# A Mamba scan and expert kernel: a third working bank, a new hand-written schedule, and a scatter product that walks channels outermost

## The chip, the core and the metric

The kernel runs on one core of a Trainium2 chip. The core has a matrix engine (PE; its weight loads are the rows PEld), a vector engine (DVE), a scalar engine (ACT), GpSimd (POOL) and a queue for transfers (SP), which run side by side and meet at semaphores. Matrix products land in PSUM, of which this kernel uses eight banks of 512 float32 per partition; everything else lives in SBUF. The metric is device time in microseconds of one execution, as the median of several runs.

## The reference

Input `x` is 8 rows x 1024 steps x 128 channels. Two Mamba blocks read it, one forwards and one backwards; a gate mixes them; a normalised mixture of experts follows. What matters here is the Mamba block:

```python
xz = x @ W_in + b_in
xp, z = xz[..., :Di], xz[..., Di:]                # Di = 256
xp = silu(causal_dw_conv(xp, conv_w, conv_b))
dt, Bm, Cm = split(xp @ W_xproj)                  # N = 16 states per channel
delta = softplus(dt @ W_dt + b_dt)
dA = exp(delta[..., None] * A)
dBx = delta[..., None] * Bm[:, :, None, :] * xp[..., None]
h = dAt * h + dBxt                                # lax.scan over the 1024 steps
y = einsum('bdn,bn->bd', h, ct) + xp * Dp
y = y * silu(z)
return res + y @ W_out + b_out
```

and after it `(gate * value + (1 - gate) * fwd + (1 - gate) * bwd) / 2`, with `gate` and `value` from products with `[fwd, bwd]`.

## The kernel before

**Units, groups, slots.** A row has four units (two directions x two chunks of 512 steps, `unit_of`). In a unit the 256 channels x 16 states are 4096 recurrences, scanned as 32 groups of 128 partitions; one group is one scan of 512 steps on the vector engine (`scan`, L887). A slot is the place in the program of one group's scan: 32 slots a unit, 128 a row, 1024 in all. Every engine's program is written out by hand in a function `step(b, s, ...)`, called once for each slot. In it `unit(rel)` is true in the slot that lies `rel` slots from the start of a unit (`unit(-20)` is slot 12 of the unit before), `whole(rel)` the same for a row. So a number in `step` decides behind which scan an instruction stands. Rows 1 to 6 are a hardware loop with the same body.

**What a scan needs.** `da` = exp(delta*A) is made by ACT two slots ahead (`decay`, four buffers). The scan's second input is a PSUM bank of `bb`: PE turns `uB` into it two slots ahead (`turn_back`, four 128x128 transposes, L1082), and waits for the bank, which the scan `DEEP` = 4 slots earlier must have read. `uB` is the product of the turned u = delta*xp (`uT`) with B: for each round of 8 groups and each of four 128-step blocks, 4 products of 256 elements, three on ACT (L655) and `TD` = 1 on the vector engine (`times_b`, L871). These 16 products a unit stand in slots 0 to 3 of each round of 8, each behind that slot's scan.

**What follows a scan.** After each odd slot POOL multiplies two scan results by C in place (`two_groups`, L471; in units 0 and 2 of a row it first saves the two last states, L467). PE sums four groups over their states (`reduce`, L1099, at slots `LAG` + 3 + 4m = 7, 11, ...), and only then may the scan eight slots later overwrite `hs` (`HRING` = 8): scans 0, 4, 8, ... of a unit wait for it.

**What is made for the units to come.** `W` is two PSUM banks through which all other products go, one after another: the convolution as four shifted products (`product_x`), z, `dbl`, the turned B (`turn_b`), delta, the turned u, the output product (`product_out`, taken out by `take_out`, L676), the gate and value products, and the turns of whole rows. Softplus is exp, one, ln, back on ACT (`softplus_exp`, `softplus_one`, `softplus_ln`, `softplus_back`), the residue on POOL (`softplus_residue`, L444) and two sums and more on the vector engine (L855, L860). `bb` (4), `Y` (2) and `W` (2) are the eight banks.

The experts' part follows when the last row is done.

## Time and profile before

| | |
|---|---|
| median of 3 runs | 2792.52 us (2785.96 to 2795.89) |
| the profiled execution | 2794.86 us |
| its span, first to last instruction | 2793.1 us |
| first scan starts, last scan ends | 73.49 us, 2172.18 us |
| slots in that stretch | 1024 |
| vector engine busy in it | 1856.63 us |

The profile is of one execution. A row of a view that groups instructions gives line, engine, operation, what is written and read, the count, then busy time, the mean of one in ns, and the idle time of the engine just before such instructions with what ended it. A timeline row gives the start, the time taken, and in brackets the idle time before.

### The profile page before, as it was taken

To read this page: it belongs to the slowest core of one execution; us is meant where nothing else is said; L and a number is where in the kernel's file an instruction comes from. 1 tells how busy PE (TensorE), PEld (TensorE's weight loads), DVE (VectorE), ACT (ScalarE), POOL (GpSimd) and SP (SyncE) were. 2 spreads that over 40 slices of the span, in tenths; PEclk is the share of its full clock that TensorE was granted. 3 is DMA by queue.
4 is the path that set the end of the run, shared out by engine and by line. 5 is a ranking of instruction groups with operands and counts; after the bars stand their busy time and mean duration, and the time that the engine had idled before them with its cause. 6 is when DMAs were issued, how large, how long until landed. Compare 5 with 4: busy or idle time off the path is not lost. (4 is left out here: it accounts for less than half of the span.)

```text
span 2793.1 us, 41175 instructions
## 1 busy us (share of the span) xinstructions
PE 2040.5 (73%) x10777; PEld 1215.8 (44%) x10777; DVE 2213.1 (79%) x3360; ACT 2071.8 (74%) x4136; POOL 1876.1 (67%) x1436
## 2 busy tenths in 40 slices
PE   4777787778777877887787778777877524999930
PEld 2433443344344433443344444343444323999920
DVE  3888898989898989898988898888899554555753
ACT  4988898889888988888798889888987111566621
POOL 1677677767776776777677767766777355654776
PEclk8888999888998998899889989988897655999965
DMA  7322222222222222232222222222222335777832
GB/s 247 79 59 54 54 65 62 54 62 69 62 57 63 62 61 65 64 75 66 65 65 62 54 62 62 64 54 61 58 66 56 94 119 187 245 250 238 272 97 64
DMA packets 157573, 256.74 MB, mean 92 GB/s; under 512 B 24348, under 2 KB 66520, under 8 KB 157016
## 3 DMA queue, kind: packets, MB, share of 16 engines
q1 hardware_dynamic: 148888, 225.11, 29.1%
q0 software_dynamic: 8192, 16.79, 2.1%
q10 hardware_dynamic: 256, 12.06, 1.3%
q8 instruction: 101, 1.65, 0.3%
q14 instruction: 136, 1.11, 0.1%
HBM read 199.33 MB, written 66.60 MB: 95 GB/s over the span
## 5 line engine op out<-in xcount | busy, mean ns | idle before, releaser
L471 POOL TENSOR_TENSOR hs<-hs,Crep 128x1024 f32<-128x1024 f32 x512 | 1216.3, 2379 | 240.4 <-DVE hs L887 214.6
L1082 PEld LDWEIGHTS bb<-ident,uB 128*128 128x128 f32 x4096 | 521.5, 154 | 675.1 <-issue 379.6
L668 ACT ACTIVATE da<-Drep,negA 128x512 f32<-128x512 f32 x1024 | 731.4, 714 | 108.2 <-DVE hs L887 101.6
L1082 PE MATMUL bb<-ident,uB 128*128 128x128 f32 x4096 | 694.7, 303 | 109.5 <-DVE hs L887 97.2
L887 DVE TENSOR_TENSOR_SCAN hs<-da,bb 128x512 f32<-128x512 f32 x512 | 610.0, 1207 | 134.2 <-PE Y L1099 90.9
L887 DVE TENSOR_TENSOR_SCAN hs<-da,carry,bb 128x512 f32<-128x512 f32 x512 | 641.2, 1267 | 83.4 <-PE Y L1099 65.7
L655 ACT ACTIVATE uB<-uT,BT 128x256 f32<-128x256 f32 x1536 | 688.1, 497 | 0.0
L871 DVE TENSOR_SCALAR uB<-uT,BT 128x256 f32<-128x256 f32 x512 | 356.5, 697 | 3.1 <-ACT uT L645 3.1
L1099 PE MATMUL Y<-hs,red 128*32 128x512 f32 x2048 | 309.3, 660 | 12.2 <-POOL hs L471 11.8
L1027 PE MATMUL W<-x2T,Wk 128*128 128x512 f32 x512 | 259.2, 612 | 5.7 <-DVE Wk L828 5.0
L1039 PE MATMUL W<-x2T,Wz 128*128 128x512 f32 x128 | 98.2, 861 | 173.9 <-ACT fbT L676 173.9
L444 POOL TENSOR_TENSOR w1p<-ex,w1p 128x512 f32<-128x512 f32 x64 | 95.8, 1497 | 183.5 <-ACT w1p L633 183.5
L1898 PEld LDWEIGHTS Ob<-wbuf,hT 128*128 128x128 f32 x1472 | 192.0, 191 | 16.1 <-ACT hT L1576 0.2
L1898 PE MATMUL Ob<-wbuf,hT 128*128 128x128 f32 x1472 | 193.4, 274 | 0.0
L467 POOL COPY carry<-hs 128x2 f32<-128x2 f32 x256 | 47.6, 186 | 208.2 <-DVE hs L887 208.1
L1888 PE MATMUL Hb<-xhi,w1s 128*128 128x512 f32 x368 | 160.8, 438 | 0.0
L1478 POOL DMA_INDIRECT xg_scratch<-xln,slot x128 | 128.5, 1004 | 43.4 <-issue 36.0
L1045 PE MATMUL W<-xp,Wdbc 128*96 128x512 f32 x128 | 90.7, 799 | 90.5 <-DVE xp L843 90.5
L1504 POOL DMA_INDIRECT ya<-yg_scratch,slot x128 | 128.9, 1007 | 36.9 <-issue 36.9
L1570 ACT ACTIVATE xhi<-Tx 128x512 fp32r<-128x512 f32 x46 | 27.5, 599 | 125.6 <-PE Tx L1874 122.8
L1757 DVE TENSOR_TENSOR Ob<-Ob,wbuf 128x512 f32<-128x512 f32 x46 | 32.1, 698 | 108.8 <-PE Ob L1898 108.8
L1576 ACT ACTIVATE hT<-Hb,wbuf 128x512 f32<-128x512 f32 x184 | 116.3, 683 | 0.0
(192 smaller groups left out, 2876.1 us busy)
## 6 DMA issues: line engine op xcount, KB each, us to landing
Drep<-delta_scratch SPq DMA_DIRECT2D x256, 256.0 KB, 4.6
Crep<-c_scratch SPq DMA_DIRECT2D x512, 64.0 KB, 2.1
w1s<-w1tab_scratch SPq DMA_DIRECT2D x46, 512.0 KB, 4.0
wbuf<-wtab_scratch SPq DMA_DIRECT2D x46, 450.0 KB, 4.7
delta_scratch<-lg SPq DMA_DIRECT2D x64, 256.0 KB, 2.0
xtile<-xg_scratch SPq DMA_DIRECT2D x46, 256.0 KB, 3.0
yg_scratch<-ytile SPq DMA_DIRECT2D x46, 256.0 KB, 2.3
xn<-in_L_attn_x SPq DMA_DIRECT2D x8, 512.0 KB, 6.9
```

Source lines behind the costliest of these rows:

```text
L471: nc.gpsimd.tensor_tensor(h, h, Crep[:, r:r + 1, :].to_broadcast([P, 2, CH]), ALU.mult) \
L655: nc.scalar.activation(uB[:, r % 2, t, :, 32 * n:32 * n + 32], uT[:, u % 2, t, :].rearrange("p (g c) -> p g c", c=32), ACT.Copy, scale=BT[ ...
L668: nc.scalar.activation(da[:, s % DEEP, :], Drep[:, k, :], ACT.Exp, scale=negA[:, at:at + 1]) \
L871: nc.vector.tensor_scalar(uB[:, r % 2, t, :, 32 * n:32 * n + 32], uT[:, u % 2, t, :].rearrange("p (g c) -> p g c", c=32), BT[:, u % 2, t, ...
L887: nc.vector.tensor_tensor_scan(directed(hs[:, s % HRING, :], d), directed(da[:, s % DEEP, :], d), directed(bb[:, s % DEEP, :], d), initial ...
L1027: product = nc.tensor.matmul(W[:, half, :], Wk[:, d, k, P * half:P * half + P], x2T[:, at:at + CH], start=(k == 0), stop=(k == TAPS - 1))
L1082: last = nc.tensor.transpose(bb[:, s % DEEP, P * t:P * t + P], uB[:, r % 2, t, k, :], ident[:, :])
L1099: last = nc.tensor.matmul(Y[32 * q:32 * q + 32, half, :], red[:, :], hs[:, s % HRING, :], start=False, stop=(r == ROUNDS - 1), skip_group_ ...
L1478: nc.gpsimd.indirect_dma_start(out=xg[b], out_offset=bass.IndirectOffsetOnAxis(slot[:, b, k, t:t + 1], 0), in_=xln[:, b, t, :], in_offset= ...
L1504: nc.gpsimd.indirect_dma_start(out=ya[:, c % NF, k, j, :], out_offset=None, in_=yg[b], in_offset=bass.IndirectOffsetOnAxis(slot[:, b, k, t ...
L1888: last = nc.tensor.matmul(Hb[:, n % HB, :], w, xx[:, g % 2, :], start=(m == 0), stop=(m == 2))
L1898: last = nc.tensor.matmul(Ob[:, q, j, :], hT[:, n % HB, P * j:P * j + P], wbuf[:, k, E_W2 + DM * f:E_W2 + DM * f + DM], start=(f == 0 and ...
```

## The change

The two `W` banks get a helper: `bb` has three banks instead of four, and the eighth bank is a tile `V` of its own. B's turn, the output product, gate, value and both row turns go through `V` (a row turn in two halves now), and the waits that kept `W` apart for them are gone. `LAG` is 3, so a group sum stands one slot earlier, and it is now the first thing in PE's slot. Nearly every number in the five `step` functions moves by one to a few slots. ACT's two additions of softplus (`softplus_one`, `softplus_back`) are one POOL instruction over 128x1024 elements. The sum of the directions has its own tile `ts`. `times_b` of the vector engine writes the same values to the same places, but its access patterns run over 32 channels outermost and over 8 blocks innermost: neighbouring elements are now 512 bytes apart in `uB` and 128 bytes apart in `uT`, where they were adjacent before.

```diff
-LAG = 4
+LAG = 3
+SHIFT = GROUPS + 9
+B_BUFFER = [(s + SLOTS) % 3 if s < SHIFT else s % 3 for s in range(SLOTS)]
+
+def b_buffer(s):
+    own = B_BUFFER[s]
+    return own, max(e for e in range(s - 6, s) if B_BUFFER[e % SLOTS] == own)
...
-    bb = pb("bb", [P, DEEP, CH])
+    bb = pb("bb", [P, 3, CH])
+    V = pb("V", [P, CH])
...
@@ POOL @@
+        def softplus_back(b, u):
+            pool.wait_ge(exp_ready.sem, exp_ready.at(b, u + 1))
+            pool.wait_ge(delta_ready.sem, delta_ready.at(b, NH * u))
+            nc.gpsimd.tensor_scalar(w1p[:, :, :], ex[:, :, :], 1.0, -1.0, ALU.add, ALU.add).then_inc(back_ready.sem, 1)
@@ ACT @@
-            nc.scalar.activation(w1p[:, :, :], ex[:, :, :], ACT.Identity, bias=ones[:, 0:1]).then_inc(onep_ready.sem, 1)
...
-            nc.scalar.activation(w1p[:, :, :], w1p[:, :, :], ACT.Identity, bias=ones[:, 1:2]).then_inc(back_ready.sem, 1)
@@ vector engine, times_b @@
-            nc.vector.tensor_scalar(uB[:, r % 2, t, :, 32 * n:32 * n + 32],
-                                    uT[:, u % 2, t, :].rearrange("p (g c) -> p g c", c=32),
+            nc.vector.tensor_scalar(uB[:, r % 2, t, :, 32 * n:32 * n + 32].rearrange("p g c -> p c g"),
+                                    uT[:, u % 2, t, :].rearrange("p (g c) -> p c g", c=32),
                                     BT[:, u % 2, t, 4 * r + n:4 * r + n + 1], None, ALU.mult).then_inc(ubd_ready.sem, 1)
@@ PE @@
         def product_z(b, u, half):
...
-            if half == 1:
-                pe.wait_ge(fb_ready.sem, fb_ready.at(b, u - 1))
...
-            pe.wait_ge(h_ready.sem, h_ready.at(b, s - DEEP + 1))
+            own, before = b_buffer(s)
+            pe.wait_ge(h_ready.sem, h_ready.at(b, before + 1))
...
@@ PE, step @@
+            for m in range(RSLOTS):
+                if at := unit(LAG + 3 + 4 * m):
+                    reduce(at[0], RSLOTS * at[1] + m)
             if at := slot(-2):
                 turn_back(*at)
             for half in range(NH):
                 if at := unit(3 + 4 * half):
                     skip(*at, half)
-            for m in range(RSLOTS):
-                if at := unit(LAG + 3 + 4 * m):
-                    reduce(at[0], RSLOTS * at[1] + m)
@@ vector engine, step @@
-                if at := unit(-34 + 3 * half):
+                if at := unit(-36 + 2 * half):
                     silu_x(*at, half)
...
-                    if at := unit(RSLOTS * r - 8 + i):
+                    if at := unit(RSLOTS * r - 9 + i):
```

On PE, at the turn from the first unit of row 0 to its second, the program before reads as follows (`bb<-ident,uB` x4 is the turn of one slot, `Wdbc` the product that waits for the vector engine's `silu_x`, `diagD` the skip product that opens `Y`, `red` the group sum, 32x512 x4):

```order
L1099 MATMUL Y<-hs,red 32x512 x4
L1082 MATMUL bb<-ident,uB 128x128 x4
L1045 MATMUL W<-xp,Wdbc 96x512
L1082 MATMUL bb<-ident,uB 128x128 x8
L1045 MATMUL W<-xp,Wdbc 96x512
L1082 MATMUL bb<-ident,uB 128x128 x4
L1089 MATMUL Y<-xp,diagD 128x512
L1099 MATMUL Y<-hs,red 32x512 x4
L1082 MATMUL bb<-ident,uB 128x128 x4
L1053 MATMUL W<-ident,dbl 128x16 x4
```

and now:

```order
L1097 MATMUL Y<-hs,red 32x512 x4
L1080 MATMUL bb<-ident,uB 128x128 x8
L1037 MATMUL W<-xp,Wdbc 96x512
L1080 MATMUL bb<-ident,uB 128x128 x8
L1037 MATMUL W<-xp,Wdbc 96x512
L1097 MATMUL Y<-hs,red 32x512 x4
L1080 MATMUL bb<-ident,uB 128x128 x8
L1087 MATMUL Y<-xp,diagD 128x512
L1080 MATMUL bb<-ident,uB 128x128 x8
L1060 MATMUL W<-dbl,Wdt 128x512
```

The group sum stood behind the second `Wdbc` product and the skip product; it now stands ahead of the skip product, a slot earlier.

On the vector engine, at the same place, before (`hs` is the scan, `uB` the product with B, `xp` is `silu_x`, `yg` is `gate_y`):

```order
L887 SCALAR_TENSOR_TENSOR hs<-da,bb 128x512
L836 TENSOR_TENSOR W<-W,edge 128x3
L887 SCALAR_TENSOR_TENSOR hs<-da,carry,bb 128x512
L871 TENSOR_SCALAR uB<-uT,BT 128x8x32
L887 SCALAR_TENSOR_TENSOR hs<-da,carry,bb 128x512
L871 TENSOR_SCALAR uB<-uT,BT 128x8x32
L896 TENSOR_TENSOR yg<-Y,sz 128x512
L843 SCALAR_TENSOR_TENSOR xp<-th,W 128x512
```

and now:

```order
L841 SCALAR_TENSOR_TENSOR xp<-th,W 128x512
L885 SCALAR_TENSOR_TENSOR hs<-da,bb 128x512
L869 TENSOR_SCALAR uB<-uT,BT 128x32x8
L885 SCALAR_TENSOR_TENSOR hs<-da,carry,bb 128x512
L869 TENSOR_SCALAR uB<-uT,BT 128x32x8
L894 TENSOR_TENSOR yg<-Y,sz 128x512
L885 SCALAR_TENSOR_TENSOR hs<-da,carry,bb 128x512
L869 TENSOR_SCALAR uB<-uT,BT 128x32x8
```

The products begin one slot earlier and have the shape 32x8 instead of 8x32; `silu_x` of the second half has moved from behind scan 1 to ahead of scan 31.

## Rows read from the trace of the kernel before

**Rows 1.** The page, part 1: busy us, share of the span, instructions.
```profile
PE 2040.5 (73%) x10777; PEld 1215.8 (44%) x10777; DVE 2213.1 (79%) x3360; ACT 2071.8 (74%) x4136; POOL 1876.1 (67%) x1436
```

**Rows 2.** Stretches: us; busy us of PE, PEld, DVE, ACT, POOL; granted clock.
```profile
73.49:2172.18 2098.69, 1624.78 (x8206) 857.02 (x8204) 1856.63 (x2139) 1812.81 (x3375) 1500.80 (x989) 0.89 0.25 62
...
922.00:1189.00 267.00, 208.34 (x1047) 109.97 (x1046) 235.71 (x276) 230.95 (x431) 190.64 (x128) 0.89 0.26 63
```

**Rows 3.** Groups by line and form, vector engine.
```profile
L887 DVE TENSOR_TENSOR_SCAN hs<-da,carry,bb 128x512 f32<-128x512 f32 x512 | 641.2, 1267 | 83.4 <-PE Y L1099 65.7 <-issue 16.0 <-ACT da L668 1.6
L887 DVE TENSOR_TENSOR_SCAN hs<-da,bb 128x512 f32<-128x512 f32 x512 | 610.0, 1207 | 134.2 <-PE Y L1099 90.9 <-issue 34.5 <-PE bb L1082 7.3
L871 DVE TENSOR_SCALAR uB<-uT,BT 128x256 f32<-128x256 f32 x512 | 356.5, 697 | 3.1 <-ACT uT L645 3.1
...
L855 DVE TENSOR_TENSOR lg<-lg,rl 128x1024 f32<-128x1024 f32 x32 | 39.1, 1223 | 26.9 <-ACT lg L640 26.9
```

**Rows 4.** Timeline of the vector engine, slots 4 and 8 to 13 of one unit.
```profile
1005.05 2.33 DVE L887 TENSOR_TENSOR_SCAN hs<-da,bb 128x512 f32<-128x512 f32 x2 [2.29 <-PE Y L1099]
...
1011.90 1.22 DVE L887 TENSOR_TENSOR_SCAN hs<-da,bb 128x512 f32<-128x512 f32 x1 [1.70 <-PE Y L1099]
1013.04 0.33 DVE L871 TENSOR_SCALAR uB<-uT,BT 128x256 f32<-128x256 f32 x1
...
1015.79 1.67 DVE L871 TENSOR_SCALAR uB<-uT,BT 128x256 f32<-128x256 f32 x1
...
1025.08 1.22 DVE L887 TENSOR_TENSOR_SCAN hs<-da,bb 128x512 f32<-128x512 f32 x1 [2.10 <-issue]
```

**Rows 5.** Timeline of PE ahead of the wait of slot 4.
```profile
999.85 1.33 PE L1045 MATMUL W<-xp,Wdbc 128*96 128x512 f32 x2 [3.99 <-DVE xp L843]
...
1003.68 1.20 PE L1099 MATMUL Y<-hs,red 128*32 128x512 f32 x8
```

**Rows 6.** Timeline of ACT ahead of scan 13 of that unit.
```profile
1021.90 1.13 ACT L633 ACTIVATE w1p<-w1p,ones 128x1024 f32<-128x1024 f32 x1
...
1024.28 0.71 ACT L668 ACTIVATE da<-Drep,negA 128x512 f32<-128x512 f32 x1
```

**Rows 7.** The product with B, first 400 us left out: ns min/median/max.
```profile
L871 DVE TENSOR_SCALAR uB<-uT,BT x427: 317/328/2407, 400.0 to 2156.8; 128x256 f32<-128x256 f32 x143
```

**Rows 8.** Timeline of POOL at the second product of rows 4.
```profile
1014.93 2.37 POOL L471 TENSOR_TENSOR hs<-hs,Crep 128x1024 f32<-128x1024 f32 x1
```

**Rows 9.** Groups by form, vector engine: adjacent elements, and elements at a distance.
```profile
L1734 DVE TENSOR_REDUCE w2mean<-wbuf 128x4 f32<-128x512 f32 x8 | 5.4, 681 | 0.0
...
L828 DVE TENSOR_TENSOR Wk<-hs 128x256 f32<-128x256 f32 x8 | 4.9, 616 | 0.3
...
L1710 DVE TENSOR_REDUCE posf<-pick 128x32 f32<-128x256 f32 x4 | 2.2, 584 | 0.0
...
L1722 DVE TENSOR_REDUCE b2mean<-b2all 128x8 f32<-128x1024 f32 x1 | 1.2, 1210 | 0.0
...
L826 DVE TENSOR_SCALAR hs<-hs,cols 128x512 f32<-128x512 f32 x2 | 1.0, 488 | 0.1
L1669 DVE TENSOR_TENSOR both<-pick 128x256 f32<-128x256 f32 x2 | 0.8, 425 | 0.1
...
L825 DVE TENSOR_SCALAR Wz<-hs,cols 128x256 f32<-128x256 f32 x2 | 0.7, 354 | 0.1
```

**Rows 10.** Groups by form, PE and ACT.
```profile
L1082 PE MATMUL bb<-ident,uB 128*128 128x128 f32 x4096 | 694.7, 303 | 109.5 <-DVE hs L887 97.2 <-ACT uB L655 7.0 <-issue 2.8
...
L1027 PE MATMUL W<-x2T,Wk 128*128 128x512 f32 x512 | 259.2, 612 | 5.7 <-DVE Wk L828 5.0
...
L1039 PE MATMUL W<-x2T,Wz 128*128 128x512 f32 x128 | 98.2, 861 | 173.9 <-ACT fbT L676 173.9
...
L633 ACT ACTIVATE w1p<-w1p,ones 128x1024 f32<-128x1024 f32 x32 | 36.2, 1133 | 0.0
```

**Rows 11.** Timeline of the vector engine, eight scans of the last unit.
```profile
2162.70 9.48 DVE L887 TENSOR_TENSOR_SCAN hs<-da,carry,bb 128x512 f32<-128x512 f32 x8 [0.86 <-PE Y L1099]
```

More of the change, by code:

```diff
@@ L379, in step @@
                     spread_delta(*at, half)
-                if at := unit(-18 + half):
+                if at := unit(-17 + half):
                     store_delta(*at, half)
@@ L499, in step @@
             for c in range(NCH):
-                if (row := whole(147 + GROUPS * c)) is not None:
+                if (row := whole(143 + GROUPS * c)) is not None:
                     sum_directions(row, c)
@@ L503, in step @@
                 rstds_in(row)
-            if (row := whole(223)) is not None:
+            if (row := whole(197)) is not None:
                 rstds_gated(row)
@@ L526, in _ @@
         act.wait_ge(made["a_made"].sem, 2)
-        nc.scalar.activation(halfbg[:, :], cols[:, C_BG:C_BG + 1], ACT.Copy).then_inc(sum_copied.sem, 1)
-        act.wait_ge(sum_copied.sem, 1)
+        nc.scalar.activation(halfbg[:, :], cols[:, C_BG:C_BG + 1], ACT.Copy).then_inc(made["a_made"].sem, 1)
+        act.wait_ge(made["a_made"].sem, 3)
         act.wait_ge(loaded.sem, LOADS)
@@ L726, in step @@
             if at := unit(-23):
-                softplus_one(*at)
                 softplus_ln(*at)
             if at := unit(-22):
-                softplus_back(*at)
-                gate_z(*at, 0)
-            if at := unit(43):
+                nc.scalar.preload_act_table_set("exp_and_others")
+            for half in range(NH):
+                if at := unit(-21 + half):
+                    gate_z(*at, half)
+                if at := unit(-14 + half):
+                    take_u(*at, half)
+            if at := unit(44):
                 take_out(*at)
-            if at := unit(-21):
-                nc.scalar.preload_act_table_set("exp_and_others")
             if at := unit(-19):
-                gate_z(*at, 1)
-            if at := unit(-18):
                 tanh_z(*at)
-            if at := unit(-15):
-                take_u(*at, 0)
-            if at := unit(-13):
-                take_u(*at, 1)
             for k in range(TILES // 2):
@@ L749, in step @@
             for c in range(NCH):
-                if (row := whole(150 + GROUPS * c)) is not None:
+                if (row := whole(144 + GROUPS * c)) is not None:
                     gate(row, c)
-            if (row := whole(-43)) is not None:
-                evacuate_x2(row)
-            if (row := whole(215)) is not None:
-                take_sum(row, after)
-        for s in range(FIRST, -40):
+                if (row := whole(-48 + 4 * c)) is not None:
+                    evacuate_x2(row, c)
+                if (row := whole(186 + 4 * c)) is not None:
+                    take_sum(row, c)
+            if (row := whole(228)) is not None:
+                act.wait_ge(x3_ready.sem, x3_ready.at(row, 1))
+        for s in range(FIRST, -42):
             step(0, s, False, True)
         act.wait_ge(made["prep_dve"].sem, PREP_DVE)
-        for s in range(-40, SLOTS):
+        for s in range(-42, SLOTS):
             step(0, s, False, True)
@@ L961, in step @@
             for c in range(NCH):
-                if (row := whole(151 + GROUPS * c)) is not None:
+                if (row := whole(149 + GROUPS * c)) is not None:
                     gated_sum(row, c)
@@ L972, in step @@
                 aggregate_in(row)
-            if (row := whole(222)) is not None:
+            if (row := whole(196)) is not None:
                 aggregate_gated(row)
-            if (row := whole(240)) is not None:
+            if (row := whole(211)) is not None:
                 make_x3(row)
@@ L1002, in _, with turn, turn_x2 @@
         last.then_inc(made["bias_mm"].sem, 1)
-        def turn(src, signal):
-            for t in range(TILES):
-                last = nc.tensor.transpose(W[:, t // 4, P * (t % 4):P * (t % 4) + P], src[:, t, :], ident[:, :])
+        def turn(src, c, signal):
+            for t in range(TILES // 2):
+                last = nc.tensor.transpose(V[:, P * t:P * t + P], src[:, TILES // 2 * c + t, :], ident[:, :])
             last.then_inc(signal.sem, 1)
-        def turn_x2(b):
-            pe.wait_ge(ut_ready.sem, ut_ready.at(b, 0))
-            pe.wait_ge(x2_ready.sem, x2_ready.at(b, TILES))
-            turn(tok, x2_turned)
+        def turn_x2(b, c):
+            pe.wait_ge(x2_ready.sem, x2_ready.at(b, TILES // 2 * (c + 1)))
+            if c == 0:
+                pe.wait_ge(fb_ready.sem, fb_ready.at(b, -2))
+            else:
+                pe.wait_ge(x2T_ready.sem, x2T_ready.at(b, c))
+            turn(tok, c, x2_turned)
         def product_x(b, u, half, k):
@@ L1183, in step @@
                 for k in range(2):
-                    if (row := whole(148 + GROUPS * c + k)) is not None:
+                    if (row := whole(143 + GROUPS * c + 4 * k)) is not None:
                         products_gated(row, c, k, inside)
-            if (row := whole(-44)) is not None:
-                turn_x2(row)
-            if (row := whole(214)) is not None:
-                turn_sum(row, inside, after)
+                if (row := whole(-49 + 4 * c)) is not None:
+                    turn_x2(row, c)
+                if (row := whole(185 + 4 * c)) is not None:
+                    turn_sum(row, c)
         pe.wait_ge(made["prep_dve"].sem, 4)
-        for s in range(FIRST, -40):
+        for s in range(FIRST, -42):
             step(0, s, False, True)
@@ L1195, in _ @@
         pe.wait_ge(made["half_made"].sem, 10)
-        for s in range(-40, SLOTS):
+        for s in range(-42, SLOTS):
             step(0, s, False, True)
```

206 lines of the change are left out of this document (91 added, 115 removed).

## The prediction

> **What bounds the kernel now.** I read the page first: no engine is full, the vector engine is nearest with 79% of the span [rows 1]. The Mamba part is 2098.7 of the 2793.1 us, and there it is busy 1856.6 us, 88%; ACT has 1812.8, PE 1624.8, POOL 1500.8 [rows 2]. A row of the loop takes about 267 us, so a unit of 32 slots takes 66.7 us: 58.9 busy, 7.8 idle on the vector engine [rows 2]. In the same way ACT stands at 57.7 a unit (230.95 / 4), POOL at 47.7 [rows 2]. So the question is what the vector engine does in its 58.9 us, and what it waits for in the 7.8.
>
> The waits stand in the groups by line: of 242.1 us idle in the stretch (2098.69 - 1856.63), 156.6 are ended by the group sum on PE (65.7 + 90.9), 50.5 by nothing visible ("issue"), 26.9 by ACT's logarithm, 7.3 by the turned bank [rows 2, 3]. The timeline shows where: scan 4 waits 2.29 us, scan 8 1.70, scan 13 2.10 [rows 4]. Behind the first stands PE's own queue: it waited 3.99 us for `silu_x`, and then had the `Wdbc` products, a turn, the skip product and the sums in a row, done at 1004.88 us (1003.68 + 1.20), and scan 4 began at 1005.05 [rows 4, 5]. Behind the third stands ACT: a softplus addition of 1.13 us starts 2.38 us ahead of the `da` that ends at 1024.99, with no idle time between, and the scan starts at 1025.08 [rows 4, 6].
>
> Inside the busy time one operation is odd. A product with B takes 328 ns in the median and 697 in the mean [rows 3, 7]. The long one of rows 4 runs from 1015.79 to 1017.46; POOL's multiply runs from 1014.93 to 1017.30 [rows 4, 8]. The product waits inside its own duration until POOL's instruction is through, and ends 0.16 us later. Over 512 products this is 356.5 - 512 x 0.328 = 188.6 us [rows 3, 7].
>
> **The change part by part.** The sum is made against the profiled execution, 2794.9 us, of which 1.8 lie around the span; it is 2.3 above the median of the runs.
>
> *The waits.* In the order of now the sum stands ahead of the skip product, and two slots lie between `silu_x` and the first `Wdbc` product; the queue of rows 5 is gone. The 173.9 us that PE waits for `take_out` [rows 10] go, since `V` takes that product; they were mostly hidden, so I count them at nothing: what hides them is that PE is two slots ahead. Two additions of 1.13 us a unit leave ACT (the second has its row, the first is like it) [rows 10]; one of them stands just ahead of the `da` of rows 6. I expect 85% of 156.6 + 50.5 + 26.9 = 234 us to go: -199. That leaves 43 us, 1.3 a unit.
>
> *Waits for POOL in their place.* Scans 0 and 8 waited just ahead of a product with B, and in that time POOL's multiply ran out; the product of 1013.04 took 0.33 us for this reason [rows 4]. Without the wait it is one of the long ones. In a round of products two of four stand behind an even scan, one scan (1.21 us) after POOL has begun its 2.37 us [rows 3, 8]. If every such product is as long as the one of rows 4, 256 x (1.67 - 0.33) = 343 us are waited, 154 more than now. The bounds are 0 and +154; I take a little over half, +83, as the moved `yg` and the softplus sums stand between some of them.
>
> *The walk.* The product has the same 256 elements. At adjacent ones the tensor-scalar form costs 134 ns for 256 more (488 - 354), 0.52 ns each, so two elements per step of 1.04 ns, where a reduction costs 1.03 ns each (681 for 512, 1210 for 1024) [rows 9]. What distance costs shows in two others: a reduction reading at 128 bytes takes 584 ns where 256 adjacent ones take 417 (681 - 256 x 1.033), 0.65 ns an element more; the taps product, one input at 16 bytes, takes 616 against 425, 0.75 more [rows 9]. No row has a write at a distance. If the product goes on with two elements per step, it makes 128 steps: bounds 0 (hidden) and 128 x (0.65 + 0.75) = 180 ns, if write and read add. I take 130: 512 x 0.13 = +67. I take it too that it goes on waiting for POOL, since operation, type, count and memories stay the same. The Trainium skill speaks for both (Vector Engine (DVE) Microarchitecture Reference, section 5.1): the mode that feeds one tensor through both ports asks for SBUF at both ends and an even outermost count, and 32 is as even as 8; nothing in it depends on the innermost step. No row here has that mode with a step. Section 5.2 of the same page, on runs of adjacent pairs, gives 1.98 ns against 1.054 when every operand hops at every element; taken per step, an estimate from that page would be 119 ns and +61 us in place of +67.
>
> *POOL's new instruction.* One tensor-scalar over 1024 elements, 32 times. No row has one of that size on POOL; the two-input multiply bounds it at 2.37 us from above [rows 8], zero from below; I take 2. POOL goes from 47.7 to at most 50.1 a unit and stays behind the vector engine. It begins after exp, not after two more additions, so the residue isn't later. Nothing on the path, but it can hold up one product or sum; that is in the +83.
>
> *The tail.* Gate and value now share `V`, so the value product waits for the gate's tanh over 512 elements, 0.71 us if it is like `da` [rows 6], and a hand-over, twice; and the last turn goes in two halves: +4.
>
> Sum: -199 + 83 + 67 + 4 = -45; 2794.9 - 45 = 2749.9, and with the 2.3 down to the median 2748 us.
>
> **The rivals.** *The product leaves the two-element mode* (18%). Its inner step is no longer one, and every fast row has adjacent elements [rows 9]. Then it would run at one element per step, without the wait for POOL if that comes with the mode. It would cost 0.328 + 0.133 for the rate, and up to 0.75 x 256 = 0.19 for the distance: about 0.61 us. That is -199 - 189 + 512 x 0.28 (143) + 4 = -241; but then ACT is at 55.5 of some 60 us a unit and waits come back, I add 57: 2610. Section 5.1 of the page named above, in the Trainium skill, speaks against it; no row tells.
>
> *The walk costs more* (12%). Both halves of the product may disturb each other, so that all 256 elements pay: 256 x 0.75 x 2 = 0.38 us. Then 512 x 0.38 = +197 in place of 67: 2878, slower. It decides from 0.22 us per product, since 0.13 + 45/512 eats the gain.
>
> *The third bank* (15%). PE may turn slot s + 2 only after scan s - 1, so it must be done within two scans; before it had three. Scans follow at 1.19 us in dense stretches (9.48 / 8) [rows 11]. In slots 22 to 25 PE has two convolution products each now, 2 x 0.61, beside a turn of four transposes that took 0.68 us on average (694.7 / 1024) [rows 10]: 1.9 us a slot against 1.19, 2.8 us late over four slots, less a lead of one to two scans. If 1.2 to 2 us a unit are waited for `bb`, that is 38 to 64 us more: 2786 to 2812, slower at the far end; it decides at 45/32 = 1.4 us a unit. For it speaks that the turns wait for scans already, 97.2 us; against it that the same 97.2 us show PE ahead of the scans most of the time [rows 10], and that `bb` held up the scans for 7.3 us in all [rows 3].
>
> *The gain is all given back* (10%): the waits for POOL rise by the full 154, and 2794.9 - 199 + 154 + 67 + 4 - 2.3 = 2819 at the edge; with a distance cost of 0.07 us it is 2788, no change.
>
> **How the numbers follow.** The forecast has 45%; alone it spans 2680 (no cost for distance, few new waits) to 2785. The range of all: 2610 less a little on one side, past 2808 towards 2878 on the other: 2600 to 2840, which leaves out most of the costly walk and the lower edge of the fast case. Faster by over 0.3% (about what a measurement of this kernel can tell, 8 us) takes most of the forecast and all of the first rival: 0.61. Within 0.3%: 0.12. Slower: 0.27.
>
> **What would show it.** In the profile after: waits of the scans for the group sum fall from 156.6 to under 50 us; the product's minimum goes from 317 to about 450 ns and its maximum stays near 2.4 us if it still waits for POOL; if its spread is gone and all are near 0.6, the first rival holds. The first scan to the last should take about 2050 us. The scans' waits for `bb` should stay under 40 us. ACT's busy time falls by 70 us, POOL's grows by 40 to 76. I am wrong if the distance cost or the bank is mis-sized by more than 0.09 us a product or 1.4 us a unit.

## The result: 1.3% slower, and where the time went

The changed kernel takes **2825.63 us** in the median of 4 runs (2818.39 to 2834.95), the kernel before 2789.24 on the same chip: a ratio of 1.0126, 95% interval 1.0093 to 1.0158. The forecast was 2748, faster. The profiled executions say the same: the span went from 2793.1 to 2828.8 us, +35.7.

The page of the changed kernel, part 1 (busy us, share, instructions), answers to [rows 1]:

```profile
PE 2113.6 (75%) x10777; PEld 1221.2 (43%) x10777; DVE 2341.9 (83%) x3360; ACT 2019.2 (71%) x4088; POOL 2015.8 (71%) x1468
```

The stretch from the first scan to the end of the last, with the columns of [rows 2]:

```profile
77.76:2206.64 2128.88, 1697.08 (x8200) 863.11 (x8198) 1983.51 (x2138) 1760.55 (x3325) 1637.72 (x1020) 0.90 0.25 61
```

The stretch grew by 30.2 us (2128.88 - 2098.69). In it the vector engine is 126.9 us **more** busy (1983.51 - 1856.63) and 96.7 us less idle (145.4 against 242.1). The first scan starts 4.3 us later, and after the last scan it takes 1.3 us longer: 30.2 + 4.3 + 1.3 = 35.8. So the waits did fall, but not by what was hoped, and longer vector instructions took more than that gave. The granted clock of TensorE was 0.89 in the stretch before and is 0.90 now, so it is not the cause. The groups of the changed kernel by line and form (busy us, mean ns, then idle time before and what ended it) name them; they answer to [rows 3, 10] (PEld is PE's weight load, here that of the group sum):

```profile
L1080 PE MATMUL bb<-ident,uB 128*128 128x128 f32 x4096 | 683.5, 299 | 377.8 <-DVE hs L885 365.2 <-issue 8.1 <-ACT uB L665 1.6
L885 DVE TENSOR_TENSOR_SCAN hs<-da,carry,bb 128x512 f32<-128x512 f32 x512 | 638.5, 1266 | 59.6 <-PE bb L1080 54.2 <-issue 5.1
L885 DVE TENSOR_TENSOR_SCAN hs<-da,bb 128x512 f32<-128x512 f32 x512 | 608.7, 1206 | 68.4 <-PE bb L1080 60.6 <-issue 6.8 <-ACT da L678 1.0
...
L869 DVE TENSOR_SCALAR uB<-uT,BT 128x256 f32<-128x256 f32 x512 | 469.4, 917 | 3.1 <-ACT uT L655 3.1
L1097 PE MATMUL Y<-hs,red 128*32 128x512 f32 x2048 | 403.1, 698 | 57.0 <-POOL hs L488 56.8
L1097 PEld LDWEIGHTS Y<-hs,red 128*32 128x32 f32 x2048 | 56.6, 114 | 224.1 <-POOL hs L488 153.9 <-issue 68.5
L456 POOL TENSOR_SCALAR w1p<-ex 128x1024 f32<-128x1024 f32 x32 | 117.6, 3674 | 50.7 <-ACT ex L642 49.9 <-issue 0.5
L858 DVE TENSOR_TENSOR lg<-lg,w1p 128x512 f32<-128x512 f32 x64 | 94.6, 1480 | 4.3 <-POOL w1p L461 2.9
...
L927 DVE TENSOR_SCALAR ts<-ts,mvG,rsG 128x128 f32<-128x128 f32 x64 | 68.2, 1110 | 2.2 <-POOL rsG L506 2.2
...
L853 DVE TENSOR_TENSOR lg<-lg,rl 128x1024 f32<-128x1024 f32 x32 | 39.2, 1225 | 25.7 <-ACT lg L650 25.7
```

In the kernel before, four of these groups read (L860 is now L858, L930 is L927, L1099 is L1097):

```profile
L860 DVE TENSOR_TENSOR lg<-lg,w1p 128x512 f32<-128x512 f32 x64 | 114.3, 1787 | 1.4 <-POOL w1p L444 1.3
L930 DVE TENSOR_SCALAR tok<-tok,mvG,rsG 128x128 f32<-128x128 f32 x64 | 22.2, 391 | 2.2 <-POOL rsG L489 2.2
L1099 PE MATMUL Y<-hs,red 128*32 128x512 f32 x2048 | 309.3, 660 | 12.2 <-POOL hs L471 11.8
L1099 PEld LDWEIGHTS Y<-hs,red 128*32 128x32 f32 x2048 | 43.6, 114 | 121.0 <-issue 74.7 <-POOL hs L471 46.3
```

Scans take what they took. No scan waits for the group sum any more (156.6 before), but they wait 114.8 us for the turned bank (54.2 + 60.6; 7.3 before). The product with B rose from 356.5 to 469.4 us, the normalisation (L927) from 22.2 to 68.2.

**The new wait, in one place.** A timeline of the changed kernel (start, us, in brackets the idle time before); the lines left out are other work:

```profile
1010.32 9.46 POOL L488 TENSOR_TENSOR hs<-hs,Crep 128x1024 f32<-128x1024 f32 x4
...
1012.72 1.05 PE L1097 MATMUL Y<-hs,red 128*32 128x512 f32 x4 [1.58 <-POOL hs L488]
...
1015.05 1.92 PE L1097 MATMUL Y<-hs,red 128*32 128x512 f32 x4 [1.27 <-POOL hs L488]
...
1016.90 1.81 PE L1080 MATMUL bb<-ident,uB 128*128 128x128 f32 x8
1018.05 1.22 DVE L885 TENSOR_TENSOR_SCAN hs<-da,bb 128x512 f32<-128x512 f32 x1 [2.81 <-PE bb L1080]
```

POOL has four multiplies behind one another. The group sum waits for two of them, and since it now stands ahead of the turn, the turn stands behind it in PE's queue, though nothing it needs is late. The scan then waits 2.81 us for the turn.

**The longer instructions, in another.** The same view, vector engine and POOL:

```profile
1052.91 2.63 DVE L927 TENSOR_SCALAR ts<-ts,mvG,rsG 128x128 f32<-128x128 f32 x2
1053.12 2.35 POOL L488 TENSOR_TENSOR hs<-hs,Crep 128x1024 f32<-128x1024 f32 x1
...
1065.62 2.37 POOL L488 TENSOR_TENSOR hs<-hs,Crep 128x1024 f32<-128x1024 f32 x1
...
1066.49 1.75 DVE L869 TENSOR_SCALAR uB<-uT,BT 128x256 f32<-128x256 f32 x1
```

Both vector instructions end within 0.3 us of POOL's (1055.54 after 1055.47, 1068.24 after 1067.99). They wait inside their own time, as the prediction had read it of the product; two normalisations of some 0.33 us each took 2.63. It is so for nearly all: of the 246 products over 0.7 us 242 end some 0.24 us behind a POOL instruction (all 147 of the kernel before, some 0.15 us behind), and the 35 normalisations over 0.7 us all end 0.08 to 0.09 us behind one.

### The profile page after: what moved, and what is told of

Its sections match the earlier page's. It is cut to its first block and busy times, and to the rows that moved or that the text cites. A ratio compares the mean times of both kernels' runs of the same rounds, so it can differ in the third digit from the quotient of the medians.

```text
span 2828.8 us, 41138 instructions
## 1 busy us (share of the span) xinstructions
PE 2113.6 (75%) x10777; PEld 1221.2 (43%) x10777; DVE 2341.9 (83%) x3360; ACT 2019.2 (71%) x4088; POOL 2015.8 (71%) x1468
## 5 line engine op out<-in xcount | busy, mean ns | idle before, releaser
L1080 PE MATMUL bb<-ident,uB 128*128 128x128 f32 x4096 | 683.5, 299 | 377.8 <-DVE hs L885 365.2
L1080 PEld LDWEIGHTS bb<-ident,uB 128*128 128x128 f32 x4096 | 492.4, 151 | 912.6 <-DVE hs L885 620.6
L885 DVE TENSOR_TENSOR_SCAN hs<-da,carry,bb 128x512 f32<-128x512 f32 x512 | 638.5, 1266 | 59.6 <-PE bb L1080 54.2
L885 DVE TENSOR_TENSOR_SCAN hs<-da,bb 128x512 f32<-128x512 f32 x512 | 608.7, 1206 | 68.4 <-PE bb L1080 60.6
L869 DVE TENSOR_SCALAR uB<-uT,BT 128x256 f32<-128x256 f32 x512 | 469.4, 917 | 3.1 <-ACT uT L655 3.1
L1097 PE MATMUL Y<-hs,red 128*32 128x512 f32 x2048 | 403.1, 698 | 57.0 <-POOL hs L488 56.8
L1021 PE MATMUL W<-x2T,Wk 128*128 128x512 f32 x512 | 244.8, 603 | 5.3 <-DVE Wk L826 5.3
L484 POOL COPY carry<-hs 128x2 f32<-128x2 f32 x256 | 66.7, 261 | 233.3 <-DVE hs L885 233.2
L456 POOL TENSOR_SCALAR w1p<-ex 128x1024 f32<-128x1024 f32 x32 | 117.6, 3674 | 50.7 <-ACT ex L642 49.9
L1097 PEld LDWEIGHTS Y<-hs,red 128*32 128x32 f32 x2048 | 56.6, 114 | 224.1 <-POOL hs L488 153.9
L1021 PEld LDWEIGHTS W<-x2T,Wk 128*128 128x128 f32 x512 | 89.4, 194 | 72.9 <-issue 67.2
```

The costliest lines, as they stand in the source:

```text
L869: nc.vector.tensor_scalar(uB[:, r % 2, t, :, 32 * n:32 * n + 32].rearrange("p g c -> p c g"), uT[:, u % 2, t, :].rearrange("p (g c) -> p c ...
L885: nc.vector.tensor_tensor_scan(directed(hs[:, s % HRING, :], d), directed(da[:, s % DEEP, :], d), directed(bb[:, b_buffer(s)[0], :], d), i ...
L1021: product = nc.tensor.matmul(W[:, half, :], Wk[:, d, k, P * half:P * half + P], x2T[:, at:at + CH], start=(k == 0), stop=(k == TAPS - 1))
L1080: last = nc.tensor.transpose(bb[:, own, P * t:P * t + P], uB[:, r % 2, t, k, :], ident[:, :])
L1097: last = nc.tensor.matmul(Y[32 * q:32 * q + 32, half, :], red[:, :], hs[:, s % HRING, :], start=False, stop=(r == ROUNDS - 1), skip_group_ ...
```

## The experiments

A median in us is followed by its ratio to the kernel before on the same chip, with the 95% interval in brackets. The kernel before took 2789.2 to 2795.3 us on the chips used, so a difference of a few us between medians of two chips says little. "Long" products are those over 0.7 us: 147 of 512 before, 246 after.

### One part of the change at a time

**The walk, undone and alone.** In the first kernel `times_b` of the changed kernel has the order of before; in the second the kernel before has the new order.

```diff
-            nc.vector.tensor_scalar(uB[:, r % 2, t, :, 32 * n:32 * n + 32].rearrange("p g c -> p c g"),
-                                    uT[:, u % 2, t, :].rearrange("p (g c) -> p c g", c=32),
+            nc.vector.tensor_scalar(uB[:, r % 2, t, :, 32 * n:32 * n + 32],
+                                    uT[:, u % 2, t, :].rearrange("p (g c) -> p g c", c=32),
```

> The changed kernel with the vector engine's products in the old order (blocks outermost, channels innermost); all else as changed. If the walk costs its 91 ns at the minimum (408 against 317) and no more, 512 x 0.091 = 47 us go: about 2779, so no slower than before. If the longer product also lengthens the wait for POOL (a round with two waited products is longer twice), 60 to 110 us go: 2715 to 2765. The rival, that the walk is hidden behind POOL's multiply anyway and the new order of the rest is what costs: under 15 us, 2811 or more. The minimum of the product should be 317 to 320 ns again, and its maximum stay near 2.3 us.

> The kernel before with nothing but the new walk order of the vector engine's products. If the walk's price is the same under both schedules: 47 us at least, 2836 or more. If the idle time of the vector engine before the scans (242 us) takes it up in part: 20 to 40 us, 2810 to 2830. If it left the two-element mode, the long products would vanish; the profile of the changed kernel already speaks against it (maximum 2.24 us).

Measured: undone 2795.09, 1.0021 [1.0000, 1.0041]; alone 2812.98, 1.0085 [1.0059, 1.0111]. So the walk costs 23 us of the median alone and 31 in the changed kernel. By its own line, minimum/median/maximum in ns with the first 400 us left out, first of the changed kernel:

```profile
L869 DVE TENSOR_SCALAR uB<-uT,BT x427: 408/508/2197, 400.9 to 2189.8; 128x256 f32<-128x256 f32 x143
```

then of the kernel before with the new walk:

```profile
L871 DVE TENSOR_SCALAR uB<-uT,BT x428: 407/429/2501, 398.4 to 2167.1; 128x256 f32<-128x256 f32 x143
```

The undisturbed product goes from 317 to 408 ns [rows 7], and the waits up to 2.5 us are still there: so I read it as still in the same mode. (At one element per step the prediction's rows give 0.328 + 0.133 = 0.461 us, an estimate, and 408 ns is less.) 512 x 91 ns = 47 us of work, of which half to two thirds reach the end.

**The sum's place.** The changed kernel with `reduce` behind `turn_back`, and then that with the old walk as well.

```diff
-            for m in range(RSLOTS):
-                if at := unit(LAG + 3 + 4 * m):
-                    reduce(at[0], RSLOTS * at[1] + m)
             if at := slot(-2):
                 turn_back(*at)
+            for m in range(RSLOTS):
+                if at := unit(LAG + 3 + 4 * m):
+                    reduce(at[0], RSLOTS * at[1] + m)
```

> The changed kernel with the group sum behind the bank's turn in PE's slot, as before, LAG still 3. If the waits for bb come from turns that stand behind a sum which itself waits for POOL, they fall by half or more (115 to under 60 us) and 20 to 60 us go: 2765 to 2805. If they come from having three banks alone (a turn can't start before the scan two slots back is done), nothing changes: 2815 to 2835. If the sum's place was needed, waits for the sum come back: slower than 2835.

> The changed kernel with the old walk order and the sum behind the bank's turn. Each alone took about 30 us off (2795 and 2793 from 2826). If they act on different things, 2760 to 2768, faster than before by about 1%. If they share their gain (less product time only makes the vector engine wait longer for POOL), 2780 or more.

Measured: 2792.66, 1.0001 [0.9987, 1.0016], and with the old walk 2791.18, 0.9987 [0.9968, 1.0006]. Waits of the first (engine, line, released by: us, times, longest):

```profile
DVE hs L885 <- PE bb L1080: 34.3, 33, 1.6
DVE hs L885 <- PE Y L1097: 27.4, 26, 2.8
```

80 us of waits for the turn went, 27 for the sum came, and the median fell by 33 us. But undoing both parts gave 34 us and not 31 + 33. So with the sum behind the turn the walk costs next to nothing (2792.66 against 2791.18), and with the old walk the sum's place costs little (2795.09 against 2791.18). The products of the changed kernel with the old walk, and then the waits with both parts undone, show how:

```profile
L869 DVE TENSOR_SCALAR uB<-uT,BT 128x256 f32<-128x256 f32 x512 | 421.7, 824 | 3.1 <-ACT uT L655 3.1
```

```profile
DVE hs L885 <- PE bb L1080: 59.3, 57, 1.6
DVE hs L885 <- PE Y L1097: 53.0, 40, 2.5
```

With the old walk, moving the sum only swaps one wait for the other: 113.5 us for the turn and none for the sum become 59.3 and 53.0. (The profiled execution with both undone took 2802.7 us, 11.5 over its median.)

**The third bank alone.** The kernel before with three banks of `bb`.

```diff
-    bb = pb("bb", [P, DEEP, CH])
+    bb = pb("bb", [P, 3, CH])
...
```

> The kernel before with three banks for bb instead of four, one bank left unused; nothing else. If three banks are a main cost of the changed kernel (its waits for bb were 115 us, 34 with the sum behind the turn), 30 to 110 us slower: 2820 to 2900, with waits for bb over 50 us in the profile. If the bank matters only behind a sum that waits: under 20 us, 2790 to 2810.

Measured: 2778.15, 0.9942 [0.9922, 0.9962]. The bank alone costs nothing:

```profile
DVE hs L897 <- PE Y L1110: 161.1, 128, 5.7
...
DVE hs L897 <- PE bb L1093: 4.2, 10, 1.0
```

It is even some 16 us faster; the products have 138 long ones, and why they are fewer stays open.

**The two softplus additions.** The changed kernel with both on ACT again; and one in which POOL's instruction covers 64 of 512 columns of each half, the other columns being left at zero, which leaves out part of the computation.

```diff
-            nc.gpsimd.tensor_scalar(w1p[:, :, :], ex[:, :, :], 1.0, -1.0, ALU.add, ALU.add).then_inc(back_ready.sem, 1)
+            nc.gpsimd.tensor_scalar(w1p[:, :, 0:64], ex[:, :, 0:64], 1.0, -1.0, ALU.add, ALU.add).then_inc(back_ready.sem, 1)
```

> The changed kernel with the two softplus additions on ACT again, as before, in the slots of exp's successors. POOL's one instruction took 3.67 us where I had bounded it at 2.37; with it POOL is late for the multiplies, the sums wait for them and the turned banks behind the sums. If that is the main cause of the 115 us of waits for bb, these fall below 60 us and the whole by 40 us or more: under 2786. If ACT is then late again (the wait of scan 13), part is given back: 2790 to 2815. If POOL's instruction is harmless, 2820 or more.

> The changed kernel in which POOL's softplus instruction covers 64 of the 512 columns of each half; the rest of w1p is left as it is, so the residue is not that of the reference. Nothing else changes, so it prices POOL's 3.67 us an instruction (118 us in all, about 100 of it taken out). If POOL's time is what makes products, sums and banks late: 40 to 100 us less, 2725 to 2785. If it stands where POOL was idle (246 us idle before its multiplies): under 15 us, 2811 or more.

Measured: on ACT 2892.77, 1.0344 [1.0294, 1.0393]; shortened 2820.00, 1.0097 [1.0072, 1.0122]. On ACT they cost 67 us more: waits for nothing visible rise from 11.8 to 76.0, and those for the logarithm from 25.7 to 56.6. So this part of the change is a gain. The 95 us that the shortened instruction frees on POOL give some 5 us, which the intervals do not tell from nothing. Its groups show where they go:

```profile
L854 DVE TENSOR_TENSOR lg<-lg,rl 128x1024 f32<-128x1024 f32 x32 | 78.8, 2462 | 23.1 <-ACT lg L651 23.1
...
L457 POOL TENSOR_SCALAR w1p<-ex 128x128 f32<-128x128 f32 x32 | 22.1, 691 | 48.9 <-ACT ex L643 48.5 <-issue 0.2
```

The softplus sum, 1223 ns before and 1225 after, now takes 2462 in the mean: POOL reaches its next multiply sooner, and another vector instruction meets it. 19 of the 32 sums take over 3 us, and each of these ends 1.08 us behind a multiply with C.

**The normalisation at its old slots.** The changed kernel with `normalise_sum`, `make_x3` and the store where they stood; the first of the moved numbers is

```diff
-                if (row := whole(201 + 2 * k)) is not None:
+                if (row := whole(228 + 2 * k)) is not None:
                     normalise_sum(row, range(2 * k, 2 * k + 2))
...
```

> The changed kernel with the normalising of a row, its last addition and its store as late as before (slots 228 to 240 in place of 201 to 211). The 64 normalising instructions took 68 us in place of 22, since they stand in the slots in which POOL has its long instruction. If each of these waits is on the path: 30 to 46 us less, 2780 to 2796. If the vector engine would only wait elsewhere for the banks: under 10 us, 2816 or more.

Measured: 2824.97, 1.0113 [1.0086, 1.0140], no change. L927 fell from 68.2 to 34.4 us; the product rose from 469.4 to 484.8 and L858 from 94.6 to 105.6, and the scans' waits for nothing visible from 11.8 to 22.8. The waits moved on.

### A product that does not wait

Two instructions over 3 and 5 of the 8 blocks, in the old order, in place of one over 8. The source is then one run of 96 or 160 elements, the target has 3 or 5 rows.

```diff
+            for g0, g1 in ((0, 3), (3, 8)):
+                nc.vector.tensor_scalar(uB[:, r % 2, t, g0:g1, 32 * n:32 * n + 32],
+                                        uT[:, u % 2, t, 32 * g0:32 * g1].rearrange("p (g c) -> p g c", c=32),
...
```

> The changed kernel with the sum behind the turn, old walk order, and each product of the vector engine split in two, over 3 and over 5 blocks, so that the source is one run of an even count and the destination has an odd outermost count. By the Trainium skill (Vector Engine (DVE) Microarchitecture Reference, section 5.1) this leaves the mode with two elements per step, and with it the wait for POOL. Then the two take about 0.28 + 0.35 us with no long ones at all, 1024 x 0.24 us stepped, instead of 421 to 481 us in all: 60 to 120 us less than the 2765 expected without the split, 2645 to 2705. If the wait for POOL stays with an odd count, the second instruction of a pair only adds its fixed part: 2790 to 2860, with a maximum over 1.9 us.

> The kernel before, its products split over 3 and 5 blocks (odd outermost count); nothing else. In the changed schedule the split took 95 us off (2791 to 2696). If the old schedule wins as much or more, 2650 to 2700, the new schedule has given nothing in itself. If the waits for the sum (157 us) stay and take the gain up: 2730 to 2780, and the new schedule is what makes the split worth its 95 us.

> Split products with the sum ahead of the bank's turn, as the changed kernel has it; otherwise as the run of 2696 us. The place of the sum was worth 33 us with the new walk, 4 us with the old one. If the sum's place matters by itself: 2720 or more. If it matters only while products wait for POOL: 2690 to 2705.

> Split products, sum behind the turn, and softplus' first addition on ACT (1.13 us a unit), the second on POOL as a one-operation instruction. If POOL takes less time for one operation than for two (under 2.4 us in place of 3.67) and ACT has the room: 10 to 40 us under 2696. If ACT is late again as with both additions (which cost 67 us): 2700 to 2750.

Measured: in the changed kernel with the sum behind the turn 2695.90, 0.9648 [0.9618, 0.9678]; in the kernel before 2702.63, 0.9697 [0.9650, 0.9743]; with the sum ahead 2712.52, 0.9712 [0.9695, 0.9728]; with the first softplus addition on ACT 2737.77, 0.9794 [0.9770, 0.9817]. In the last one the waits for the logarithm rise from 26.3 to 59.4 us: even one addition more is too much for ACT. The stretch of the first, and its two groups:

```profile
76.15:2074.19 1998.04, 1615.37 (x8199) 841.56 (x8197) 1807.01 (x2645) 1744.93 (x3324) 1610.28 (x1020) 0.91 0.26 64
```

```profile
L870 DVE TENSOR_SCALAR uB<-uT,BT 128x160 f32<-128x160 f32 x512 | 188.9, 369 | 0.0
...
L870 DVE TENSOR_SCALAR uB<-uT,BT 128x96 f32<-128x96 f32 x512 | 146.7, 287 | 3.1 <-ACT uT L655 3.1
```

```profile
L870 DVE TENSOR_SCALAR uB<-uT,BT x1024: 276/334/380, 65.2 to 2058.6; 128x96 f32<-128x96 f32 x171
```

A pair costs 656 ns where the undisturbed product costs 328, but no instruction takes over 380 ns: none waits for POOL. That gives 95 us on the changed schedule with the sum behind the turn (2791.18 to 2695.90, both with the old order), 83 with the sum ahead (2795.09 to 2712.52), and 85 to 90 on the schedule of before (by the ratio and by the medians). The longer of the two takes (369 - 287) / 64 = 1.28 ns more per element, where rows 9 have 0.52 in the mode with two elements per step. The Trainium skill has a rule for it (Vector Engine (DVE) Microarchitecture Reference, section 5.1): the mode that feeds one tensor through both ports asks for an outermost count that is even, or odd and the same in source and target. A run of 96 against 3 rows does not fulfil that; the trace agrees, 276 to 380 ns. With products that cannot wait, the sum's place is worth 17 us (2712.5 against 2695.9), and the whole new schedule only 7 (2702.6 against 2695.9), which the intervals do not tell from nothing.

### What the schedule itself is worth

**The lag alone**, on the kernel before, without and with the split.

```diff
-LAG = 4
+LAG = 3
```

> The kernel before with one number changed: the sum over states runs 3 slots behind its scans and no longer 4, and nothing else moves. Theory 1 (what the earlier work of TensorE gains is given back as waits inside VectorE's instructions that wait for POOL): the idle time before the scans changes by under 40 us, the products' sum and the other vector instructions rise by what it falls, and the median stays within 0.5% of the kernel before (2776 to 2804). Theory 2 (the gain of the schedule is real and only the sum's place and the walk lost it): idle falls by 30 us or more with the products' sum within 10 us of 356, and the median is 20 us or more below the kernel before.

> The same one number changed, and the product with B as two instructions over 3 and 5 blocks, which showed no long waits so far (at most 383 ns each). Theory 1: with the products unable to take the waits, part of the gain stays: 5 to 30 us below the 2702.6 of the kernel before with the same split, the rest going into the make of delta and the normalisation. Theory 2: the same 20 us or more as without the split. If neither holds and it is slower than 2702.6, the later sum was not what the scans waited for.

Measured: 2746.47, 0.9838 [0.9816, 0.9859]; with the split 2701.42, 0.9667 [0.9638, 0.9697]. My theory of the time, that gains in waits are given back within the vector instructions, falls for this step: one number gives 46 us. The stretch, of an execution of 2734.76 us, 12 under the median:

```profile
73.95:2113.48 2039.53, 1609.25 (x8206) 836.08 (x8204) 1891.88 (x2139) 1806.07 (x3375) 1506.28 (x989) 0.92 0.26 63
```

Idle is 147.6 us, 94 less; waits for the sum 23.1, for the bank 10.8; busy is 35 more, 30 of it in the products (386.8). The granted clock was higher too, 0.92 against 0.89 in the stretch. Among the runs of the kernel before, those with a clock 0.01 higher over the whole program (0.856 to 0.868) are some 10 to 13 us shorter (an estimate from a line through them), and here it is 0.878 in the mean against 0.861: part of the 46 us may come with the clock, and which of the two brings the other is not shown. With the split the same number gives nothing measurable (2702.6 to 2701.4): the waits for the sum fall from 117.8 to 26.0 us, but those for nothing visible rise from 52.7 to 75.8, for the bank from 8.7 to 38.0 and for the logarithm from 28.3 to 39.0. So it pays, about a third of it is given back, and it does not add to the split.

**The other parts, added one after another** to the kernel with `LAG` 3: three banks; both softplus additions as one POOL instruction; products one slot earlier.

```diff
@@ first @@
+    bb = pb("bb", [P, 3, CH])
...
@@ second @@
+            nc.gpsimd.tensor_scalar(w1p[:, :, :], ex[:, :, :], 1.0, -1.0, ALU.add, ALU.add).then_inc(back_ready.sem, 1)
...
@@ third @@
-                    if at := unit(RSLOTS * r - 8 + i):
+                    if at := unit(RSLOTS * r - 9 + i):
...
```

> The kernel before with the sum 3 slots behind (2746.5 alone) and three turned banks (2778.2 alone): if the earlier sum and the third bank disturb each other, since PE may now turn only two scans ahead while the sum lies in the same slots, waits for the turned bank rise from 11 us to 40 or more and the median is 2770 or above. If the bank is free here too: 2730 to 2750.

> The kernel of the run ahead of it, and both additions of softplus as one POOL instruction in place of two of ACT. If POOL's additional 117 us are what eats the gain, through waits inside vector instructions, it is 20 us or more slower than the run ahead, with the products' sum up by 15 or more. If relieving ACT pays as the prediction had it: 10 to 25 us faster, with the scans' waits for nothing visible down from 66.

> The kernel of the run ahead of it, and the products with B (those of both engines) one slot earlier, as the changed schedule has them, with the old walk. If it is the products' place that puts more of them beside POOL's multiplies, long ones rise by 30 or more of 512 and it is 15 us or more slower than the run ahead. If the place is free, it is within 8 us, and what is left up to the 2791 of the changed schedule with the old walk and the sum behind the turn lies in the places of the products for the units to come and the normalisation.

Measured: 2772.73, 0.9925 [0.9905, 0.9944]; 2720.14, 0.9737 [0.9711, 0.9764]; 2744.00, 0.9815 [0.9795, 0.9834]. As a ladder from the kernel before to the changed one (waits of the scans in us from each profile; the last three rows are kernels of the sections above):

| added | median us | step | waits for sum / bank / nothing visible | products us | normalisation us |
|---|---|---|---|---|---|
| kernel before | 2793 | | 156.6 / 7.3 / 50.5 | 356.5 | 22.2 |
| `LAG` 3 | 2746.5 | -46 | 23.1 / 10.8 / 66.5 | 386.8 | 28.2 |
| three banks | 2772.7 | +26 | 27.8 / 23.5 / 65.5 | 378.9 | 28.3 |
| additions on POOL | 2720.1 | -53 | 31.8 / 31.7 / 37.5 | 373.3 | 32.6 |
| products a slot earlier | 2744.0 | +24 | 15.2 / 38.2 / 38.4 | 406.9 | 34.2 |
| all other places, `V`, halves | 2791.2 | +47 | 53.0 / 59.3 / 13.9 | 429.3 | 65.2 |
| sum ahead of the turn | 2795.1 | +4 | 0 / 113.5 / 19.6 | 421.7 | 69.0 |
| the walk (the change) | 2825.6 | +31 | 0 / 114.8 / 11.8 | 469.4 | 68.2 |

The rows come from several chips; by the ratios the last three steps are +48, +9 and +29, and the others change by at most 3.

The third rung (additions on POOL) is the fastest kernel with one product of 8 blocks, 2.6% under before. Its stretch, and that of the next row (products a slot earlier):

```profile
72.94:2098.90 2025.96, 1628.41 (x8206) 839.19 (x8203) 1884.29 (x2140) 1740.32 (x3313) 1614.12 (x1020) 0.91 0.26 64
```

```profile
76.10:2122.30 2046.20, 1638.09 (x8206) 854.57 (x8204) 1911.29 (x2138) 1743.28 (x3311) 1614.87 (x1020) 0.90 0.26 63
```

Between these two idle fell by 7 us (141.7 to 134.9) and the products rose by 33.6 us, from 730 to 795 ns each:

```profile
L880 DVE TENSOR_SCALAR uB<-uT,BT 128x256 f32<-128x256 f32 x512 | 406.9, 795 | 3.1 <-ACT uT L656 3.1
```

The long ones rose from 159 to 204. So the products' place beside POOL's multiplies costs 24 us of the median with no wait visible anywhere. The rung of "all other places" holds two of the same kind, the products again (+22) and the normalisation (+31); the scans also wait 38 us more for the sum and 21 more for the bank. This rung is the largest loss and was not taken apart further. The clock stands beside the schedule here too: the stretch has 0.91 on the third rung, 0.90 on the next, and 0.88 in the profile of the rung of all other places. The steps hold in this order only: the third bank is -16 alone and +26 behind the earlier sum.

**The best of both.** The split with the sum behind the turn, and the normalisation late as above.

> The changed kernel with the split products and the sum behind the turn (2695.9), with the normalisation, its copy and the store at their slots of before. If waits inside vector instructions only move when no product can take them either, the normalisation falls from 63 us by about 30 and the make of delta or the idle time rises by as much: 2690 to 2702. If nothing takes them, 25 to 35 us are gained: 2661 to 2671.

Measured: 2685.74, 0.9611 [0.9586, 0.9637]: 3.9% under before and the fastest of all. L928 fell by 27 us (63.4 to 36.1), L858 rose by 14 (90.0 to 104.5), and 10 us of the median stayed, with intervals that just overlap. It looks as if part of a gain is kept where the products cannot take the waits. The split on the third rung of the ladder was not tried.

## Why the prediction was wrong

**The waits: -199. Here it failed.** Together the three waits it named fell as it said: 156.6 + 50.5 + 26.9 = 234 became 0 + 11.8 + 25.7 = 37.5, which is -196. Singly they did not: the wait for the sum went whole, the one for nothing visible by 38.7 us, and the one for the logarithm stayed. The prediction gave the fall of the first to the order in PE's queue; but `LAG` 3 alone, with the old order, takes it from 156.6 to 23.1, so most of it needed no sum ahead of the turn. And 107.5 us of waits for the turned bank stand in their place (114.8 - 7.3), and the sum had no term for them. The step that failed is "in the order of now the sum stands ahead of the skip product": I read what the sum no longer waits behind, and not what now stands behind the sum. Its own wait, for POOL (46.3 us at the weight loads and 11.8 at the products before, 153.9 and 56.8 after), became the turn's. With the sum behind the turn the bank is waited for 34.3 us and not 114.8. I counted -199 net; net it was -97. The sum's place is the cause of these waits only together with the rest: with the old walk, 59.3 us for the bank and 53.0 for the sum are left when it is undone, against 31.7 and 31.8 on the third rung. Which of the other moved places brings them stays open.

**Waits for POOL in their place: +83.** Right in kind, wrong in place; that the size agrees is luck. With the old walk the products come to 421.7 - 512 x 0.328 = 253.8 us of waiting against 188.6, +65. The rest is in instructions whose length the prediction did not price: the normalisation +46.0, L858 -19.7, the last sum `x3` -6.6. Together +85.

**The walk: +67.** Right in mechanism: two elements per step go on, and so does the wait for POOL. The size is 91 ns and not 130, +47; no row there had a write at a distance, and 130 was a choice between bounds.

**POOL's instruction.** Mis-sized: 3674 ns and not at most 2.37 us, as two-input multiplies don't bound a one-input instruction with two operations. POOL's busy time rose by 140 us and not 40 to 76. That it costs nothing on the path was nearly right, some 5 us, and taking the additions from ACT is worth 53 us on the ladder. ACT's busy time fell by 53 us and not 70.

**The tail.** +4 predicted, all of it at the end; 1.3 came behind the last scan, and 4.3 at the start, for which the sum had no term.

**The sum, redone**: -97 + 85 + 47 + 6 = +41 from these rows, against +35.7 measured; of the 5 us left 4 are overlaps between the records of neighbouring instructions.

**The rivals.** "All given back" had the upper end 2819 and the right sign, but by 154 us of waits in products, of which 65 came. "The third bank" named the right wait with a price of 38 to 64 us; it was 107, and the bank alone was not the cause (4.2 us alone, 23.5 behind the earlier sum, 38.2 with the products earlier, 59.3 with all other places, 113.5 with the sum ahead). Whether the sum ahead would cost as much with four banks was not tried. "Leaves the two-element mode" did not happen; made on purpose by the split it gives 83 to 95 us, where the prediction had 138 from the row for it (2748 - 2610). "The walk costs more" is out: 91 ns is far below the 0.22 us from which it decides.

## What to carry to other kernels

Moving an instruction ahead of another in an in-order queue hands its waits to what now stands behind it: before the move, list what it waits for, not only what waits for it. When a vector instruction's mean lies far above its median and its long cases end with POOL's, read it as a wait; moving it, or what stands beside it, can move the wait to the next of its kind, as it did here. A form that doesn't wait can be worth more than a whole schedule, even at twice the work. Try a schedule's parts one at a time: here one number gave 46 us and a moved pair of additions 53, and the rest lost them again. Put the parts together one by one too: two parts that cost 31 and 33 us where each was undone alone gave 34 together.

## What the hardware showed beyond that

- The two-element mode works with a step of 128 bytes on the read and 512 on the write: 408 ns at the least for 256 elements against 317, 0.71 ns more for each pair.
- An instruction with two inputs in SBUF waits for POOL too: L854 took 2462 ns in the mean where it took 1225 with POOL otherwise placed. The Trainium skill has this (SBUF — State Buffer, section "SBUF: two separate sides"): the shared ports are held whole by whoever starts first, also against a vector instruction with two SBUF inputs. The trace agrees: the 19 long ones end 1.08 us behind POOL's multiply. The scans, whose second input lies in PSUM, did not wait so: the longest of the changed kernel's 1024 took 1.29 us.
- On POOL a one-input instruction with two additions over 1024 elements took 3674 ns, with one addition 2772 (the row is below) and a two-input multiply 2379. The records of the first two fit the starts, at 3.72 and 2.92 us from each to POOL's next instruction. More inputs were not slower.

```profile
L456 POOL TENSOR_SCALAR w1p<-w1p 128x1024 f32<-128x1024 f32 x32 | 88.7, 2772 | 147.4 <-ACT w1p L648 147.4
```
